# Layer 2's edge products and layer 3's dense products in float32r parts, layer 3's edge weights spread by PE

## The chip, the cores and the metric

The kernel runs on one core of one Trainium2 chip. Its engines (PE for matrix products, DVE for vectors, ACT for activations, POOL and SyncE, here for DMA) run their own instruction streams in order and meet only through semaphores; SyncE's queue issues nearly all plain DMAs, POOL's the indirect ones. The metric is device time in microseconds of one execution.

## What is computed

A layer norm with relu over x (100000 rows of 128), then a graph network of three convolutions over 25000 edges, each with relu and a batch norm over all rows, and x is added at the end. Layers 2 and 3 are of one kind:

```
def _graph_conv(x, src, dst, ew, Wrel, brel, Wroot, n):
    agg = segment_sum(ew[:, None] * x[src], dst, num_segments=n)
    return agg @ Wrel + brel + x @ Wroot
h = _bn(relu(_gcn_conv(xn, src, dst, ew, W1, b1, n)), g1, be1)          # 128 -> 256
h = _bn(relu(_graph_conv(h, src, dst, ew, Wrel2, brel2, Wroot2, n)), g2, be2)  # 256 -> 256
h = _bn(relu(_graph_conv(h, src, dst, ew, Wrel3, brel3, Wroot3, n)), g3, be3)  # 256 -> 128
```

## The kernel before

Five phases run one after the other behind a setup: `norm`, `l1`, `l2`, `l3`, `out`. In each, two works run side by side. The dense work takes all 100000 rows as 98 tiles of 1024 (columns in memory, channels on partitions): load, product with `Wroot` (batch norm folded into the weights at the end of the phase before), relu, statistics, store. Rows that receive edges are wrong there, and the edge work does them again: 49 chunks of 512 edges, sorted by destination. For a chunk it recomputes the source rows, weighs them (`sums`, L1279: times `cf`, the edge weights as one row copied to 128 partitions by DMA), adds up equal destinations with a scan, multiplies by `Wrel` (`rel`, L1212) and adds the destination's own product (`dst`, L1223).

The order on each engine is written by `pipeline` (L106). Every engine runs the same rounds of four turns. Each turn has a stage of every dense tile step, every second turn (the odd ones) also the edge steps; within a turn the order is that of the list handed to `side_by_side` (edges before dense), and within a work that of its stages. A stage is a pair (lag, step): with lag l a dense stage does tile T in turn T + l, an edge stage chunk c in turn 2c + 2l + 1. Dense works of layers 2 and 3 have `late` = 8 added to all lags, and their first eight tiles run at half speed from turn 0 on.

In layer 2's dense work (`dense_layer`, L969) SyncE loads a tile with lag 8 into one of four slots of `dn_hi` and first waits until the tile four before it has been multiplied (L987); products and relus have lag 9, the store 12. Products are in float32r parts there: DVE casts a piece to float32r (top, L1065) and subtracts it from the piece (rest, L1067), and PE multiplies top by top, rest by top and top by the weights' rest, three products for one. In layer 3 products are plain float32 with lag 8. PSUM has two banks for dense products, used in turn.

The edge work (`edge_layer`, L1075) has seven lags by layer (L1089): turn, src, sum, rel, dst, out are 1, 2, 3, 4, 5, 6 in layer 2 and 1, 1, 2, 2, 3, 4 in layer 3. SyncE loads what a source needs (`load_source`, L1123, lag src), the scan's rows (`load_rows`, L1130, lag sum) and the destinations' rows (`load_dst`, L1138, lag dst). In layer 2 `source_z` (L1271, DVE, lag turn) multiplies the loaded source rows `hsi` by the loaded inverse degrees `inv`; in layer 3 PE's `source` (L1190, lag src) reads `hsi`. `dst` waits for `load_dst`.

Of the kernel before, what the change touches and what calls it, by code (L numbers as in the profile page):

```python
# [23 lines left out]
FP = mybir.dt.float32  # L24
FR = mybir.dt.float32r
BF = mybir.dt.bfloat16
I32 = mybir.dt.int32
ALU = mybir.AluOpType
# [3 lines left out]
P = 128  # L32
# [159 lines left out]
def build(nc, x, src, dst, ew, prm, out):  # L192
# [47 lines left out]
    with keep:  # L240
# [5 lines left out]
        zero_row = sb("zero_row", [P, 2 * TC])  # L246
# [4 lines left out]
        wparts = [sb(f"wroot2_{n}", [C, 2, H1], FR) for n in ("top", "rest")]  # L251
# [10 lines left out]
        inv_c = sb("inv_deg_src_cols", [P, ET])  # L262
        rounds_first = sb("rounds_first", [1, 2, EI], I32)
        rounds_norm = sb("rounds_norm", [1, 3, EI], I32)
        ones = sb("ones", [P, 128])
# [3 lines left out]
        moments = sb("moments0", [C, TC])  # L269
# [7 lines left out]
        wroot[2], wfold[1] = front_sb("wroot2", [C, 2, H1]), front_sb("w1_fold", [C, 1, H1])  # L277
        mval = front_sb("map_values", [P, ET, 2])
        src_c = front_sb("src_cols", [P, ET], I32)
        ew_c = front_sb("weight_cols", [P, ET])  # L280
# [8 lines left out]
        with Phase(nc, "setup") as ph:  # L289
# [16 lines left out]
            above, count = ph.sb("above", [1, EI, DI - 1]), ph.sb("rounds", [1, 5, EI])  # L306
            pst, pst2, pst3, pst4 = ph.pb("ps", 1), ph.pb("ps2", 1), ph.pb("ps3", 1), ph.pb("ps4", 5)
# [661 lines left out]
        def dense_layer(ph, n, kb, mb, h_in, h_out, ps):  # L969
# [31 lines left out]
            def tensor(pe):  # L1001
                def products(i, j):
                    wait_use(pe, got[j], i, 16)
                    if split:
                        wait_use(pe, spl[j], i, 2 * kb * CH)
                    for u in range(per):
                        m, c = divmod(u, CH)

                        if u >= 2:
                            wait_use(pe, rl[j], i, per, u - 1)  # L1010
                        else:
                            i1, j1 = before(i, j, 1, NS)
                            wait_use(pe, rl[j1], i1, per, per - 1 + u)
                        o = ps[:, u % 2, 0:CW]
                        mc, cc = slice(m * C, (m + 1) * C), slice(c * CW, (c + 1) * CW)
                        terms = [(wf[:, k, mc], hi[:, j, k, cc]) for k in range(kb)]
                        if split:

                            w_top, w_rest = wparts
                            terms = [(a[:, k, mc], b[:, k, cc]) for k in range(kb) for a, b in  # L1020
                                     ((w_top, top[:, j % 2]), (w_top, rest[:, j % 2]), (w_rest, top[:, j % 2]))]
                        for t, (a, b) in enumerate(terms):
                            ins = pe.matmul(o, a, b, start=t == 0, stop=t == len(terms) - 1)  # L1023
                        ins.then_inc(mm[j], 1)

                return NS, [(ahead, products)], None

            def scalar(act):
                def relu(i, j):
                    wait_use(act, sto[j], i - 1, 16)  # L1030
                    wait_use(act, st[j], i - 1, per)
                    for u in range(per):
                        m, c = divmod(u, CH)
# [4 lines left out]
                return NS, [(ahead, relu)], None  # L1038

            def vector(dve):  # L1040
                def statistics(i, j):
                    for u in range(per):
                        m, c = divmod(u, CH)
                        wait_use(dve, rl[j], i, per, u + 1)
                        dve.sem_inc(gate, 1)
                        dve.bn_stats(stats[:, m, (i * NS + j) * CH + c, :], ho[:, j, m, c * CW:(c + 1) * CW]).then_inc(st[j], 1)  # L1046

                def end():
                    for j in range(NS):
                        dve.wait_ge(st[j], per * uses(NS, j))  # L1050

                return NS, [(ahead + 1, statistics)], end

            def vector_split(dve):
                def parts(i, j):


                    wait_use(dve, got[j], i, 16)
                    i2, j2 = before(i, j, 2, NS)
                    wait_use(dve, mm[j2], i2, per)  # L1060
                    for u in range(kb * CH):
                        k, c = divmod(u, CH)
                        cc = slice(c * CW, (c + 1) * CW)
                        x_u, top_u = hi[:, j, k, cc], top[:, j % 2, k, cc]
                        dve.tensor_copy(top_u, x_u).then_inc(spl[j], 1)  # L1065
                        wait_use(dve, spl[j], i, 2 * kb * CH, 2 * u + 1)
# [5 lines left out]
            return (dict(vector=vector_split, late=late), work) if split else work  # L1072


        def edge_layer(ph, n, ps, slots):  # L1075
# [17 lines left out]
            gate_l = ph.sem("ed_gate_load")  # L1093
# [6 lines left out]
            cf = ph.sb("ed_coef", [C, slots, CW])  # L1100
# [12 lines left out]
            if n == 2:  # L1113
                inv = ph.sb("ed_inv", [C, slots, CW])
                ag = ph.sb("ed_rel", [C, slots, 2, CW])
# [4 lines left out]
            BS, BD, BT, BG = 3, 5, 7, 2  # L1120

            def sync(sp):
# [40 lines left out]
                stages = [(l_src, load_source), (l_sum, load_rows), (l_dst, load_dst)]  # L1163
# [16 lines left out]
            def tensor(pe):  # L1180
# [30 lines left out]

                def rel(i, j):  # L1212

                    i1, j1 = before(i, j, 1, slots)
                    for m in range(mb):
                        wait_use(pe, rl_d[j1], i1, mb, m + 1)
                        for k in range(kb):
                            wait_use(pe, scn[j], i, kb, k + 1)
                            ins = pe.matmul(ps[:, BD + m, 0:CW], wrel[n][:, k, m * C:(m + 1) * C], se[:, j, k, :],
                                            start=k == 0, stop=k == kb - 1)  # L1220
                        ins.then_inc(mm_r[j], 1)

                def dst(i, j):  # L1223
                    i1, j1 = before(i, j, 1, slots)
                    wait_use(pe, in_c[j], i, 32)
                    if n == 3:
                        wait_use(pe, scn[j], i, kb)
                    for m in range(mb):
# [7 lines left out]
                        terms = [(wfold[n][:, k, mc], hd_in[:, j, k, :]) for k in range(kb)]  # L1236
                        if n == 3:
                            terms += [(wrel[n][:, k, mc], se[:, j, k, :]) for k in range(kb)]
# [19 lines left out]

                stages = [(l_dst, table(0))] if n < 3 else []
                stages += [(l_dst, dst)]  # L1260
                stages += [(l_dst, table(1))] if n == 2 else []
# [5 lines left out]
            def vector(dve):  # L1267
# [11 lines left out]
                def sums(i, j):  # L1279
                    wait_use(dve, in_b[j], i, 32)  # L1280
                    for k in range(kb):
                        wait_use(dve, aff[j], i, kb, k + 1)
                        dve.tensor_tensor(xa[:, j, k, :], xa[:, j, k, :], cf[:, j, :], ALU.mult).then_inc(msg[j], 1)
# [18 lines left out]
                stages = [(l_dst, statistics)]  # L1302
# [9 lines left out]
            def scalar(act):  # L1312
# [41 lines left out]
                stages = [(l_dst, table_out(0))] if n < 3 else []  # L1354
# [6 lines left out]
            return dict(sync=sync, gpsimd=gpsimd, tensor=tensor, vector=vector, scalar=scalar)  # L1361


        def fold(ph, n, blocks, groups, weight, folded, b_in, b_out, ps=None):
# [25 lines left out]
            def vector(dve):  # L1390
# [50 lines left out]
                if n == 1:  # L1441
                    w_top, w_rest = wparts
                    link(dve.tensor_copy(w_top[:, :, :], folded[:, :, :]))
                    link(dve.tensor_tensor(w_rest[:, :, :], folded[:, :, :], w_top[:, :, :].bitcast(FP), ALU.subtract))
# [140 lines left out]
        with Phase(nc, "l2") as ph:  # L1585
            ps = ph.pb("ps", 8)

            splitting, dense = dense_layer(ph, 2, 2, 2, h1, h2, ps)
            side_by_side(ph, DI, [splitting, edge_layer(ph, 2, ps, ES), dense],
# [30 lines left out]
```

## Time and profile before

| | us |
|---|---|
| median of three runs | 3828.66 (3805.29 to 3843.26) |
| the profiled execution | 3824.19 |
| its span, first to last instruction | 3822.4 |

| engine | busy us | share of the span |
|---|---|---|
| PE | 3067.8 | 80% |
| DVE | 2407.5 | 63% |
| ACT | 1848.3 | 48% |
| POOL | 1312.7 | 34% |

Layer 2's products run from 1395 to 2489 us, layer 3's from 2524 to 3283 us of the span. Read the table with care: busy time is an average over five phases with different limits, and a PE that is busy throughout isn't at its peak, as products overlap and their ends are modelled. What a step costs is read from the distance of starts in order of time. A "record" is one instruction as the profile shows it.

### The profile page before, as it was taken

What the parts mean: (1) busy time and instruction counts of PE and PEld (TensorE: products, weight loads), DVE (VectorE), ACT (ScalarE), POOL (GpSimd) and SP (SyncE); (2) the same over time, 40 slices, a digit from 0 to 9 for tenths busy, and PEclk for the clock granted to TensorE, in tenths of its full rate; (3) what the DMA queues carried; (4) which work ended last, traced back from release to release, by engine and by line L of the source; (5) the groups of instructions that cost most, each with busy time, mean ns of one, the idle gap of its engine ahead of it and who ended that gap; (6) DMA issues with size and microseconds to landing.
All of it is one profiled execution on the core that took longest, in us unless ns stands there. A gap on an engine that the chain in (4) does not pass through costs nothing. (4 is left out here: it accounts for less than half of the span.)

```text
span 3822.4 us, 48909 instructions
## 1 busy us (share of the span) xinstructions
PE 3067.8 (80%) x11465; PEld 1852.0 (48%) x11465; DVE 2407.5 (63%) x5337; ACT 1848.3 (48%) x3090; POOL 1312.7 (34%) x1194
## 2 busy tenths in 40 slices
PE   3565658889888859999999999959999999554543
PEld 2455534444444435666666666624444444333332
DVE  6576546777766768888888888844444444433332
ACT  4576735666655624555555555423433433233331
POOL 1444544545544322211211111022322322067576
PEclk9787879999999979999999999979999999755555
DMA  6586657888878759999999999769999999799997
GB/s 204 193 273 224 216 165 266 302 284 307 300 264 277 276 186 336 333 341 347 334 342 344 334 347 339 291 214 326 356 354 357 359 351 354 279 373 361 377 361 236
DMA packets 351689, 1154.88 MB, mean 302 GB/s; under 512 B 56410, under 2 KB 104051, under 8 KB 301443
## 3 DMA queue, kind: packets, MB, share of 16 engines
q1 hardware_dynamic: 285168, 1075.40, 75.8%
q0 software_dynamic: 62656, 77.70, 11.0%
q10 hardware_dynamic: 3794, 1.03, 0.1%
q8 instruction: 21, 0.34, 0.0%
q14 instruction: 50, 0.40, 0.0%
HBM read 638.65 MB, written 515.28 MB: 302 GB/s over the span
## 5 line engine op out<-in xcount | busy, mean ns | idle before, releaser
L1175 POOL DMA_INDIRECT l_ed_gathered<-agg_rows,pos_cols x392 | 410.6, 1048 | 1500.7 <-PE l_ps L1187 736.1
L1035 ACT ACTIVATE l_dn_ho<-l_ps,bias_fold 128x512 f32<-128x512 f32 x588 | 404.3, 688 | 493.8 <-PE l_ps L1023 477.9
L685 PE MATMUL l_ps<-l_dn_columns,w_fold 128*128 128x512 f32 x784 | 404.3, 641 | 104.9 <-ACT l_dn_ho L720 100.4
L1046 DVE BATCH_NORM_STATS2 bn_stats_all<-l_dn_ho 128x512 f32 (+1 forms) x588 | 370.7, 678 | 90.3 <-ACT l_dn_ho L1035 83.8
L1526 POOL DMA_INDIRECT out<-out_rows_dst,out_cols x196 | 305.2, 1557 | 284.1 <-DMA out<-out_od_ot 184.3
L609 PE MATMUL norm_ln_ps<-norm_ln_ho 128*128 128x130 f32 x1568 | 246.7, 317 | 189.3 <-ACT norm_ln_ho L597 98.8
L1023 PE MATMUL l_ps<-l_dn_hi,wroot_fold 128*128 128x512 f32 x784 | 349.8, 598 | 18.0 <-DMA l_dn_hi<-h_dense 18.0
L597 ACT ACTIVATE norm_ln_ho<-norm_ln_x,norm_ln_nbias,norm_ln_rstd 128x128 f32<-128x128 f32 x784 | 303.9, 480 | 113.1 <-DVE norm_ln_nbias L550 101.1
L1547 PE MATMUL out_ps<-ident,out_od_hi 128*128 128x128 f32 x784 | 192.1, 426 | 189.6 <-ACT out_od_hi L1535 186.8
L1023 PE MATMUL l_ps<-l_dn_top,wroot_top 128*128 128x512 f32 x784 | 329.4, 420 | 18.3 <-DVE l_dn_rest L1067 17.5
L798 POOL DMA_INDIRECT l_ed_src_rows<-h_rows,src_cols x196 | 206.0, 1051 | 372.5 <-PE l_ps L880 307.8
L609 PEld LDWEIGHTS norm_ln_ps<-norm_ln_ho 128*128 128x128 f32 x1568 | 226.3, 226 | 209.8 <-ACT norm_ln_ho L597 108.1
L1300 DVE BATCH_NORM_STATS2 bn_stats_all<-l_ed_ho 128x512 f32 (+1 forms) x147 | 97.1, 686 | 343.8 <-ACT l_ed_ho L1352 343.7
L1023 PE MATMUL l_ps<-l_dn_rest,wroot_top 128*128 128x512 f32 x784 | 309.8, 395 | 0.0
L1023 PE MATMUL l_ps<-l_dn_top,wroot_rest 128*128 128x512 f32 x784 | 306.3, 391 | 0.0
L720 ACT ACTIVATE l_dn_ho<-l_ps,bias_fold 128x512 f32<-128x512 f32 x392 | 260.8, 694 | 69.9 <-PE l_ps L685 47.0
L1240 PE MATMUL l_ps<-l_ed_hd,wroot_fold 128*128 128x512 f32 x588 | 292.6, 620 | 0.0
L639 POOL DMA_INDIRECT h_rows<-map_values,out_cols x196 | 190.2, 970 | 283.3 <-issue 210.8
L1067 DVE TENSOR_TENSOR l_dn_rest<-l_dn_hi,l_dn_top 128x512 fp32r<-128x512 f32 x392 | 271.6, 693 | 13.4
L1563 DVE TENSOR_TENSOR out_od_ot<-out_ps,out_od_xt 128x512 f32<-128x512 f32 x196 | 135.5, 692 | 227.7 <-PE out_ps L1547 216.7
L685 PEld LDWEIGHTS l_ps<-l_dn_columns,w_fold 128*128 128x128 f32 x784 | 139.3, 198 | 287.6 <-ACT l_dn_ho L720 194.8
L1547 PEld LDWEIGHTS out_ps<-ident,out_od_hi 128*128 128x128 f32 x784 | 153.2, 223 | 228.8 <-ACT out_od_hi L1535 169.2
(215 smaller groups left out, 5444.6 us busy)
## 6 DMA issues: line engine op xcount, KB each, us to landing
h_dense<-l_dn_ho SPq DMA_DIRECT2D x196, 1024.0 KB
l_dn_hi<-h_dense SPq DMA_DIRECT2D x196, 1024.0 KB, 9.8
l_dn_rows<-h_rows SPq DMA_DIRECT2D x98, 520.0 KB
h_rows<-norm_ln_ho SPq DMA_DIRECT2D x97, 520.0 KB
h_dst<-l_ed_ho SPq DMA_DIRECT2D x98, 512.0 KB
l_ed_hd<-h_dst SPq DMA_DIRECT2D x98, 512.0 KB
h_dense<-l_dn_ho SPq DMA_DIRECT2D x98, 512.0 KB, 8.8
out_od_hi<-h_dense SPq DMA_DIRECT2D x98, 512.0 KB
```

What stands on the lines that cost most here:

```text
L597: ins = act.activation(ho[:, j, g, 0:C], xt[:, j, g, :], ACT.Relu, bias=nb[:, j, g:g + 1], scale=rs[:, j, g:g + 1])
L609: ins = pe.matmul(ps[:, 0, 0:TC], ho[0:rows, j, g, 0:C], ho[0:rows, j, g, :], start=first and g == 0, stop=final and g == G - 1, skip_grou ...
L685: pe.matmul(ps[:, 2 + u % 2, 0:CW], wfold[1][:, 0, m * C:(m + 1) * C], hc[:, j % 2, c * CW:(c + 1) * CW], start=True, stop=True).then_inc( ...
L720: act.activation(ho[:, j, m, c * CW:(c + 1) * CW], ps[:, 2 + u % 2, 0:CW], ACT.Relu, bias=bfold[1][:, m:m + 1]).then_inc(rl[j], 1)
L1023: ins = pe.matmul(o, a, b, start=t == 0, stop=t == len(terms) - 1)
L1035: act.activation(ho[:, j, m, c * CW:(c + 1) * CW], ps[:, u % 2, 0:CW], ACT.Relu, bias=bf[:, m:m + 1]).then_inc(rl[j], 1)
L1046: dve.bn_stats(stats[:, m, (i * NS + j) * CH + c, :], ho[:, j, m, c * CW:(c + 1) * CW]).then_inc(st[j], 1)
L1067: dve.tensor_tensor(rest[:, j % 2, k, cc], x_u, top_u.bitcast(FP), ALU.subtract).then_inc(spl[j], 1)
L1175: pool.indirect_dma_start(tg[:, j, g, :], None, tab[n - 1][:, :], bass.IndirectOffsetOnAxis(ap=pos_c[:, t:t + 1], axis=0)).then_inc(gat[j] ...
L1240: ins = pe.matmul(o, a, b, start=False, stop=t == len(terms) - 1, skip_group_check=n == 2)
L1526: pool.indirect_dma_start(out[:, :], bass.IndirectOffsetOnAxis(ap=out_c[0:rows, t:t + 1], axis=0), rows_dst[0:rows, t, :], None, compute_o ...
L1547: ins = pe.transpose(ps[0:P, bank0 + (j % 2) * banks + b, g * C:(g + 1) * C], hi[:, j, e:e + P], ident[:, :])
```

## The change

- Layer 3's dense products are in float32r parts too, and layer 2's edge products (`rel`, `dst`). The weights' parts are made in `fold`.
- The tops are cast by ACT (`tops`, between relus; `sum_top`, `hd_top`), the rests by DVE in place, over the loaded piece (`rests`, `sum_rest`, `hd_rest`). Dense tops and rests have lag 9, dense products and relus 11 (from 9 in layer 2 and 8 in layer 3), statistics 12, stores 14. Dense loads stay at 8.
- `hd_top` and `hd_rest` come one chunk ahead of `dst` and stand behind the dense work in the list of layer 2; `load_dst` of layer 2 moves one chunk earlier.
- Layer 3's edge weights are no longer loaded as a row: DVE copies four columns (`weights`), PE turns them with `ident` into PSUM (`spread`), and `sums` reads them there.
- Buffers `ones`, `zero_row`, `moments0` and `weight_cols` change the stretch of memory they live in; this is left out below.

```diff
 # dense_layer
-            spl = ph.slots("dn_split", NS)
-            split = n == 2
-            ahead = late + split
+            tp, spl = ph.slots("dn_top", NS), ph.slots("dn_rest", NS)
+            split = True
+            ahead = late + 3 * split
-                top, rest = (ph.sb(f"dn_{x}", [C, 2, kb, W], FR) for x in ("top", "rest"))
+                top, rest = ph.sb("dn_top", [C, 2, kb, W], FR), hi.bitcast(FR)
...
+                def tops(c):
+                    def cast(i, j):
+                        if c == 0:
+                            wait_use(act, got[j], i, 16)
+                        i2, j2 = before(i, j, 2, NS)
+                        wait_use(act, mm[j2], i2, per, per - CH + c + 1)
+                        for k in range(kb):
+                            cc = slice(c * CW, (c + 1) * CW)
+                            act.activation(top[:, j % 2, k, cc], hi[:, j, k, cc], ACT.Copy).then_inc(tp[j], 1)
+                stages = []
+                for u in range(per):
+                    stages.append((ahead, relu(u)))
+                    if split and u >= per - CH:
+                        stages.append((late + 1, tops(u - per + CH)))
...
-                        dve.tensor_copy(top_u, x_u).then_inc(spl[j], 1)
-                        dve.tensor_tensor(rest[:, j % 2, k, cc], x_u, top_u.bitcast(FP), ALU.subtract).then_inc(spl[j], 1)
-                return NS, [(late, parts)], None
+                def rests(i, j):
+                    for c in range(CH):
+                        for k in range(kb):
+                            cc = slice(c * CW, (c + 1) * CW)
+                            wait_use(dve, tp[j], i, kb * CH, c * kb + k + 1)
+                            dve.tensor_tensor(rest[:, j, k, cc], hi[:, j, k, cc], top[:, j % 2, k, cc].bitcast(FP), ALU.subtract).then_inc(spl[j], 1)
+                return NS, [(ahead + 1, statistics)] + ([(late + 1, rests)] if split else []), end
 # edge_layer
-                    sp.dma_start(cf[:, j, :], line(r_ew, k)).then_inc(in_b[j], 16)
+                    if n == 2:
+                        sp.dma_start(cf[:, j, :], line(r_ew, k)).then_inc(in_b[j], 16)
-                stages = [(l_src, load_source), (l_sum, load_rows), (l_dst, load_dst)]
+                stages = [(l_src, load_source), (l_sum, load_rows), (l_dst - (n == 2), load_dst)]
+                def products(parts, top, rest, k, m):
+                    mc = slice(m * C, (m + 1) * C)
+                    return [(w[:, k, mc], b[:, k, :]) for w, b in ((parts[0], top), (parts[0], rest), (parts[1], top))]
 # rel
-                            wait_use(pe, scn[j], i, kb, k + 1)
+                            wait_use(pe, s_rs[j], i, kb, k + 1)
+                            for t, (a, b) in enumerate(products(wrel_parts, s_top, s_rest, k, m)):
 # dst
+                    else:
+                        wait_use(pe, d_rs[j], i, kb)
+                            terms = [x for k in range(kb) for x in products(wparts[2], d_top, d_rest[:, j], k, m)]
+                def spread(i, j):
+                    wait_use(pe, msg[j], i - 1, kb)
+                    wait_use(pe, cwc[j], i)
+                    for g in range(EG):
+                        ins = pe.transpose(ps[:, BW[j], g * P:(g + 1) * P], cw[:, j, g:g + 1].broadcast_to([P, C]), ident[:, :])
+                stages += [(l_src, spread)] if n == 3 else []
+                stages = [(l_rel, sum_rest)] if n == 2 else []
+                stages += [(0, weights)] if n == 3 else []
+                stages = [(l_rel, sum_top), (l_dst, table_out(0))] if n < 3 else []
+            def vector_parts(dve):
+                def hd_rest(i, j):
+                    for k in range(kb):
+                        wait_use(dve, d_tp[j], i, kb, k + 1)
+                        dve.tensor_tensor(d_rest[:, j, k, :], hd_in[:, j, k, :], d_top[:, k, :].bitcast(FP), ALU.subtract).then_inc(d_rs[j], 1)
+                return slots, [(l_dst - 1, hd_rest)], None
+            def scalar_parts(act):
+                return slots, [(l_dst - 1, hd_top)], None
 # fold
+                if n in (1, 2):
+                    for (w_top, w_rest), w in ((wparts[n + 1], folded), (wrel_parts, wrel[2]))[:3 - n]:
 # l2
-            side_by_side(ph, DI, [splitting, edge_layer(ph, 2, ps, ES), dense],
+            edges, edges_ahead = edge_layer(ph, 2, ps, ES)
+            side_by_side(ph, DI, [edges, dense_layer(ph, 2, 2, 2, h1, h2, ps), edges_ahead],
```

## Rows read from the trace of the kernel before

**Rows 1.** Busy us by stretch: length, PE, PEld, DVE, ACT, POOL; clock, DMA, GB/s
```profile
1997.20:2041.00 43.80, 43.80 (x165) 28.28 (x164) 38.64 (x65) 23.41 (x37) 8.56 (x8) 1.00 0.95 345
...
2500.00:2530.26 30.26, 7.92 (x19) 4.54 (x20) 12.47 (x32) 1.37 (x2) 7.64 (x8) 0.55 0.33 101
...
2711.82:2742.08 30.26, 30.26 (x83) 13.73 (x82) 13.65 (x18) 12.20 (x18) 8.71 (x8) 1.00 1.01 355
```

**Rows 2.** Instructions of line 1219: count, ns (min/median/max), first and last start
```profile
L1219 PE MATMUL l_ps<-l_ed_sum,wrel x392: 592/592/595, 1442.3 to 2472.5; 128*128 128x512 f32 x196
```

**Rows 3.** PE in order of time, layer 2: start, duration, line, tiles, count
```profile
2000.63 0.39 PE L1023 MATMUL l_ps<-l_dn_top,wroot_top 128*128 128x512 f32 x1
...
2005.90 0.39 PE L1023 MATMUL l_ps<-l_dn_top,wroot_rest 128*128 128x512 f32 x1
...
2006.66 0.39 PE L1235 MATMUL l_ps<-l_ed_mask,ones_row 1*128 1x512 bf16 x1
...
2013.62 3.60 PE L1219 MATMUL l_ps<-l_ed_sum,wrel 128*128 128x512 f32 x8
```

**Rows 4.** SyncE's queue in order of time, the same stretch
```profile
2000.98 0.35 SPq L989 DMA_DIRECT2D l_dn_hi<-h_dense  x1
...
2002.86 0.35 SPq L1128 DMA_DIRECT2D l_ed_inv<-row_inv_deg_src  x1
...
2022.90 0.35 SPq L989 DMA_DIRECT2D l_dn_hi<-h_dense  x1
```

**Rows 5.** DVE in order of time, the same stretch
```profile
2004.48 0.69 DVE L1067 TENSOR_TENSOR l_dn_rest<-l_dn_hi,l_dn_top 128x512 fp32r<-128x512 f32 x1
2005.09 2.47 DVE L1046 BATCH_NORM_STATS2 bn_stats_all<-l_dn_ho 128x512 f32 x4
...
2012.98 0.69 DVE L1274 TENSOR_TENSOR l_ed_hs<-l_ed_hs,l_ed_inv 128x512 f32<-128x512 f32 x1
...
2018.00 2.44 DVE L1046 BATCH_NORM_STATS2 bn_stats_all<-l_dn_ho 128x512 f32 x4
```

**Rows 6.** Longest waits, 1600 to 2400 us: total us, times, longest
```profile
DVE l_ed_hs L1274 <- DMA l_ed_inv<-row_inv_deg_src: 28.4, 24, 2.0
```

**Rows 7.** SyncE's queue and DVE in order of time, start of layer 2
```profile
1384.54 1.29 SPq L989 DMA_DIRECT2D l_dn_hi<-h_dense  x3
...
1405.01 0.92 SPq L1128 DMA_DIRECT2D l_ed_inv<-row_inv_deg_src  x1
...
1390.10 0.43 DVE L1065 CAST l_dn_top<-l_dn_hi 128x512 fp32r<-128x512 f32 x1 [5.43 <-DMA l_dn_hi<-h_dense]
...
1413.60 0.69 DVE L1274 TENSOR_TENSOR l_ed_hs<-l_ed_hs,l_ed_inv 128x512 f32<-128x512 f32 x1 [8.64 <-DMA l_ed_inv<-row_inv_deg_src]
```

**Rows 8.** PE in order of time, steady layer 3
```profile
2705.48 7.03 PE L1023 MATMUL l_ps<-l_dn_hi,wroot_fold 128*128 128x512 f32 x16
2712.44 0.39 PE L1235 MATMUL l_ps<-l_ed_mask,ones_row 1*128 1x512 bf16 x1
...
2716.30 0.60 PE L1203 MATMUL l_ps<-ident,l_ed_gathered 128*128 128x128 f32 x4
...
2720.61 7.03 PE L1023 MATMUL l_ps<-l_dn_hi,wroot_fold 128*128 128x512 f32 x16
```

**Rows 9.** PE in order of time, start of layer 3 (in brackets: idle before)
```profile
2524.21 8.52 PE L1023 MATMUL l_ps<-l_dn_hi,wroot_fold 128*128 128x512 f32 x16 [10.64 <-DMA l_dn_hi<-h_dense]
...
2542.13 6.36 PE L1023 MATMUL l_ps<-l_dn_hi,wroot_fold 128*128 128x512 f32 x8 [5.08 <-DMA l_dn_hi<-h_dense]
```

**Rows 10.** SyncE's queue in order of time, layer 3
```profile
2628.96 0.36 SPq L993 DMA_DIRECT2D h_dense<-l_dn_ho  x1
...
2631.75 0.49 SPq L1141 DMA_DIRECT2D l_ed_hd<-h_dst  x1
```

**Rows 11.** ACT's groups by form: count, busy us, mean ns, idle before
```profile
L1327 ACT ACTIVATE l_ed_xa<-l_ed_ho_src,bn_shift,bn_scale 128x512 f32<-128x512 f32 x196 | 147.6, 801 | 0.0
...
L1334 ACT ACTIVATE l_ed_rel<-l_ps 128x512 f32<-128x512 f32 x98 | 57.9, 590 | 44.5 <-PE l_ps L1219 40.2 <-issue 4.3
```

More of the change, by code:

```diff
@@ L1028, in scalar, with relu, evict @@
             def scalar(act):
[L1029 to L1033, printed above, removed]
+                def relu(u):
+                    m, c = divmod(u, CH)
+                    def evict(i, j):
+                        if u == 0:
+                            wait_use(act, sto[j], i - 1, 16)
+                            wait_use(act, st[j], i - 1, per)
                         wait_use(act, mm[j], i, per, u + 1)
@@ L1050, in end @@
                         dve.wait_ge(st[j], per * uses(NS, j))
[L1052 to L1064, printed above, removed]
-                        dve.tensor_copy(top_u, x_u).then_inc(spl[j], 1)
-                        wait_use(dve, spl[j], i, 2 * kb * CH, 2 * u + 1)
-                        dve.tensor_tensor(rest[:, j % 2, k, cc], x_u, top_u.bitcast(FP), ALU.subtract).then_inc(spl[j], 1)
-                return NS, [(late, parts)], None
+                def rests(i, j):
[5 more added lines that the diff above has]
+                return NS, [(ahead + 1, statistics)] + ([(late + 1, rests)] if split else []), end
             work = dict(sync=sync, tensor=tensor, scalar=scalar, vector=vector, late=late)
-            return (dict(vector=vector_split, late=late), work) if split else work
+            return work
         def edge_layer(ph, n, ps, slots):
@@ L1114, in edge_layer @@
                 inv = ph.sb("ed_inv", [C, slots, CW])
+                s_top, s_rest, d_top = (ph.sb(f"ed_{x}", [C, kb, CW], FR) for x in ("sum_top", "sum_rest", "hd_top"))
+                d_rest = hd_in.bitcast(FR)
+                s_tp, s_rs, d_tp, d_rs = (ph.slots(f"ed_{x}", slots) for x in ("sum_top", "sum_rest", "hd_top", "hd_rest"))
                 ag = ph.sb("ed_rel", [C, slots, 2, CW])
@@ L1235, in dst @@
                         pe.matmul(o, ones_row[:, :], mk[:, j, :], start=n != 2, stop=False, skip_group_check=n == 2)
[L1236 to L1237 removed]
+                        if n == 2:
+                            terms = [x for k in range(kb) for x in products(wparts[2], d_top, d_rest[:, j], k, m)]
+                        else:
+                            terms = [(wfold[n][:, k, mc], hd_in[:, j, k, :]) for k in range(kb)]
                             terms += [(wrel[n][:, k, mc], se[:, j, k, :]) for k in range(kb)]
@@ L1352, in dst_relu, with sum_top @@
                         act.activation(ho_d[:, j, m, :], ps[:, BD + m, 0:CW], ACT.Relu, bias=b[:, m:m + 1]).then_inc(rl_d[j], 1)
-                stages = [(l_dst, table_out(0))] if n < 3 else []
+                def sum_top(i, j):
+                    i1, j1 = before(i, j, 1, slots)
+                    wait_use(act, mm_r[j1], i1, mb)
+                    for k in range(kb):
+                        wait_use(act, scn[j], i, kb, k + 1)
+                        act.activation(s_top[:, k, :], se[:, j, k, :], ACT.Copy).then_inc(s_tp[j], 1)
+                stages = [(l_rel, sum_top), (l_dst, table_out(0))] if n < 3 else []
                 stages += [(l_dst, dst_relu)]
@@ L1359, in scalar, with hd_top @@
                 return slots, stages, None
-            return dict(sync=sync, gpsimd=gpsimd, tensor=tensor, vector=vector, scalar=scalar)
+            def vector_parts(dve):
+                def hd_rest(i, j):
+                    for k in range(kb):
+                        wait_use(dve, d_tp[j], i, kb, k + 1)
+                        dve.tensor_tensor(d_rest[:, j, k, :], hd_in[:, j, k, :], d_top[:, k, :].bitcast(FP), ALU.subtract).then_inc(d_rs[j], 1)
+                return slots, [(l_dst - 1, hd_rest)], None
+            def scalar_parts(act):
+                def hd_top(i, j):
+                    i1, j1 = before(i, j, 1, slots)
+                    wait_use(act, in_c[j], i, 32)
+                    wait_use(act, mm_d[j1], i1, mb)
+                    for k in range(kb):
+                        act.activation(d_top[:, k, :], hd_in[:, j, k, :], ACT.Copy).then_inc(d_tp[j], 1)
+                return slots, [(l_dst - 1, hd_top)], None
+            work = dict(sync=sync, gpsimd=gpsimd, tensor=tensor, vector=vector, scalar=scalar)
+            return (work, dict(vector=vector_parts, scalar=scalar_parts)) if n == 2 else work
         def fold(ph, n, blocks, groups, weight, folded, b_in, b_out, ps=None):
```

57 lines of the change are left out of this document (35 added, 22 removed).

## The prediction

> **What bounds the kernel now.** I read the stretches first, then each engine in order of time over one repeat of layers 2 and 3, then the waits, and the starts of both layers for what an interrupted queue costs. In steady layer 2 PE is busy in all of 43.80 us at the full clock, with DMA at 0.95; in steady layer 3 PE is busy in all of 30.26 us and DMA is at 1.01 [rows 1]. So both layers repeat at PE's pace with DMA close behind; every other engine has room, and the reader is to see that no DMA, SyncE or DVE wait reaches PE there. One repeat holds two dense tiles and one edge chunk, 21.92 us in layer 2 (2000.98 to 2022.90 [rows 4]) and 15.13 us in layer 3 (2705.48 to 2720.61 [rows 8]).
>
> That PE never waits depends on how far SyncE runs ahead. I count in turns, as `pipeline` does: each engine passes turns s = 0, 1, 2 ...; a stage with lag l does dense tile T in turn T + l, and edge chunk c in turn 2c + 2l + 1; edge work is in odd turns, ahead of the odd dense tile. SyncE's dense load (L985 to L989, lag 8) has four slots, so in turn s it loads tile s - 8 and waits for the product of tile s - 12. Product lag 9 in layer 2 makes that PE's turn s - 3: SyncE is three turns ahead (four in layer 3, product lag 8). The trace shows it: the even load starts at 2000.98 [rows 4], 0.35 us after PE left the odd tile at 2000.63 [rows 3], and right behind it in the same queue come this chunk's source loads (2002.86 the second), which DVE uses at 2012.98, in PE's next odd turn [rows 5]. That is already just in time: 24 times in 800 us DVE waited for exactly that load, 2.0 us at most [rows 6].
>
> **The change, part by part.** *Parts of products.* L1219 has 49 x 2 x 2 = 196 products and 392 records, so a plain product is two passes [rows 2]; eight records take 3.60 us with a 0.59 us tail [rows 3], 0.43 us a pass, 0.86 a product. A float32r product repeats every 0.229 us (2000.63 to 2005.90 in 23 steps [rows 3]), three are 0.69: 0.17 less. Layer 2's chunk has eight products to convert, 1.4 us a repeat; layer 3's two tiles have eight, 1.4 us. Perfetto Trace Analysis in the Trainium skill (Engine Utilization, its footnote) lets a two-pass fp32 product cost twice a plain one; the rows show 0.86 against 0.229, almost four times. By the page's ratio three parts would cost 0.23 us more than one product, and the change would lose 1.8 us a repeat in each layer, some 180 us in all; the measured durations decide, so I take the gain.
>
> *Splitting.* DVE loses eight casts a repeat in layer 2 and gains four subtractions (0.61 us each, 2004.48 to 2005.09 [rows 5]); in layer 3 it gains eight. ACT gains twelve copies a repeat in layer 2 and eight in layer 3. A copy from SBUF without scale isn't in the trace: it lies between the copy from PSUM, 0.590, and the scaled one from SBUF, 0.801 [rows 11]; 0.65 is my value, nearer the plain copy. ACT then works 11.7 + 7.8 of 21.9 us in layer 2, and 6.1 + 5.2 of 15.1 in layer 3 [rows 1, 11]: covered, though where an odd tile meets the next even one ACT falls behind by about a product group (the second rival).
>
> *Edge weights.* Layer 3 drops one 256 KB broadcast load a chunk, 4.8% of its 5.4 MB (355 GB/s for 15.13 us [rows 1, 8]), one SyncE issue, and gains four turns on PE (at most 0.60, as [rows 8] shows for four; 0.5 taken) and a DVE copy of 4 columns, at nothing beside DVE's idle half [rows 1]. *Folds, buffers.* Two more casts and subtractions at the layer switches, together under 2 us; buffers that move cost nothing, as no instruction of theirs changes.
>
> *Lags.* This is the part that sets my forecast. Dense products move from lag 9 (layer 2) and 8 (layer 3) to 11, the load stays at 8 and `dn_hi` keeps four slots. SyncE's load in turn s now waits for PE's turn s - 1, so everything queued behind it is issued two turns (layer 3: three) later against PE. No edge lag in SyncE follows, but for `load_dst` in layer 2.
>
> In layer 2 `load_source` of chunk c is in SyncE's turn 2c+5, behind the dense load of turn 2c+4, which now waits until PE has finished turn 2c+3. Its consumer `source_z` (L1274) is in DVE's turn 2c+3. DVE stops there until PE is through that whole turn and the load has landed. Queued behind it on DVE, in order: the sums, the statistics and rests of a tile, and last `hd_rest` of chunk c - 3, for which PE's `dst` in turn 2c+5 waits. That closes a loop of one repeat, by which each term follows the other:
> - from the end of PE's odd tile to the issue of the second source load: 0.35 + 1.88 = 2.23 us [rows 3, 4];
> - to its landing: 8.6 us, from 1405.01 to DVE's start at 1413.60 at the start of layer 2, where the queue wasn't full [rows 7]; below, 5.6 us (first of three loads on an empty queue, 1384.54 to 1390.10 [rows 7]); above, 10.1 (2002.86 to 2012.98 under full load [rows 4, 5]). I take 8.6, the same load with as many bytes around it;
> - DVE: 2012.98 to 2020.44 for source, sums and statistics, four rests 2.44, two `hd_rest` 1.22: 11.2 us with the semaphore [rows 5];
> - PE from `dst` to the end of the odd tile: 2006.66 to 2017.06 is 10.4, less 1.4, plus 24 products at 0.229 = 5.5: 14.5 us [rows 3];
> - the clock: it falls where PE idles (0.55 granted over the stretch in which layer 3 starts, between full 2.4 and half 1.2 GHz), and the first products after it are slow: 16 records took 8.52 us instead of 7.03 after 10.64 us of idling, eight took 6.36 instead of 3.6 after 5.08 [rows 1, 8, 9]. 1.5 to 2.7, I take 2.1.
>
> Sum 38.6 us a repeat, 16.7 more than now. The load's wait has this form from SyncE's turn 20 on (before, the half-speed start leaves more room), for chunks 8 to 48: 41 x 16.7 = 685 us.
>
> In layer 3 `load_source` and `load_dst` are in the same turn as their consumers on PE, and were four turns early. Now `load_dst` is issued behind the even load, when PE has only one even tile (2.75 us) left before `dst` stops for it, and behind `dst` PE holds the weights' spread, the source products and the odd tile. The loop: issue 0.35 to the dense load and 0.63 to the store (a third of 1.88 [rows 4]), then of four gaps that add to 2.79 [rows 10] three stay, 2.1: together 3.1; landing 8.6; `dst` to the end of source 8.17 [rows 8]; spread 0.5; tile 2.75; clock 2.1. Sum 25.2, 10.1 more than now, for 42 chunks: 424 us.
>
> Small terms: some 12 unstalled repeats save 1.4 us, two longer drains cost 8, the folds 2: together -7. The sum is 3824 + 685 + 424 - 7 = 4926 us, against the profiled run's own 3824.19 (its span is 3822.4, 1.8 around it); the median of the runs shown is 4 us higher, which I leave out.
>
> **The rivals.** *On the other side: the change does what it says.* PE would take 20.5 in layer 2 and 14.3 in layer 3, DMA 0.95 of 21.9 = 20.8 and 95% of 15.13 = 14.4; so 1.1 and 0.7 us over 49 repeats, 3736 us. It decides only if SyncE stays ahead. Against it: in layer 2 DVE's 11.2 and PE's 14.5 alone exceed 21.9, so even a load that lands at once doesn't open the loop; in layer 3 the landing would have to take under 1 us.
> *ACT eats the gain and nothing else happens.* Behind an odd tile's third product group ACT would have one relu, four copies and two more for `hd_top` queued before the next tile's relu, some 5 us against 4.1 us of PE work on two banks: about 1 us a repeat back, with the DMA bound in layer 3: 3824 - 20 - 34 = 3770 us. It needs the same escape from the loops.
> *The landing is short.* Stretched repeats leave the queue drained. At 5.6 us of landing and 1.5 for the clock layer 2 repeats in 35.0 and layer 3 in 21.6: 3824 + 537 + 273 - 7 = 4627. DMA: Bandwidth & Descriptors in the Trainium skill (Anatomy of one DMA, given for GpSimd's path) has 2.0 us plus bytes at 436 GB/s; for the 2.62 and 2.75 MB that SyncE issues up to the awaited load that would land 2.5 and 3.1 us sooner than I take, an estimate from that page of some 4700 us in all; the runs of before show nothing so fast with stores beside the loads.
> *Only layer 2's loop closes*, layer 3 gains as meant: 3824 + 685 - 34 = 4475. For it: layer 3's loop holds no DVE chain; against: nothing else lies between B's end and `dst`.
>
> **How the numbers follow.** Forecast 0.62; landing short 0.16; one loop only 0.07; longer than the upper bound 0.07; as meant or within ACT's price 0.08. With 10.1 for the landing and 2.7 for the clock the repeats are 40.7 and 27.3: 3824 + 771 + 512 - 7 = 5100, the upper end. The lower end takes in the one-loop case, 4475. The likeliest's own range is 4627 to 5100. About 1% is what a measurement of this kernel can tell from no change: faster 0.05, same 0.03, slower 0.92.
>
> **What would show it.** In the changed kernel's profile PE should be idle some 15 us a repeat in layer 2 ahead of L1240's line, ended by DVE's rest of `hd`, and DVE some 20 us ahead of `source_z`, ended by the DMA of the inverse degrees; in layer 3 PE idle some 9 us ahead of the mask product, ended by a DMA; the clock below 1.0 in both; the SyncE queue's waits headed by the dense load for PE. Wrong would be: PE busy throughout, source loads issued a turn before PE ends the odd tile, or float32r records spaced over 0.29 us.

## The result, and the profile after

| | before | after |
|---|---|---|
| median of ten runs, us | 3811.33 | 5038.44 |
| ratio after to before | | 1.321 (95% interval 1.3167 to 1.3253) |
| profiled execution, us | 3824.19 | 5049.18 |
| its span, us | 3822.4 | 5047.4 |

The kernel became 32% slower; 4926 us had been forecast, in a range of 4475 to 5100. Of the 1225 us between the two spans, 751 lie between layer 2's first and last dense product (1395.0 to 2483.7 us before, 1394.7 to 3234.1 after), 464 between those of layer 3 (2524.2 to 3282.9, and 3284.3 to 4507.3) and 10 between the two. One of the ten runs after took 7976 us at a granted clock of 0.438; it is a slow one, and the ratio leaves it out.

The page of the changed kernel, busy time by engine and the granted clock in 40 slices (tenths of 2.4 GHz):

```profile
PE 3218.5 (64%) x12445; PEld 2107.7 (42%) x12445; DVE 2601.0 (52%) x5586; ACT 2329.8 (46%) x4070; POOL 1287.1 (26%) x1194
PEclk9777999999888778787787877897788777775555
```

No engine is busy more than two thirds of the time, and from layer 2 on no slice is at the full clock (the one 9 there, where layer 3 starts, is 0.94). Two repeats of each layer by stretch (columns as in [rows 1], which these two lines answer):

```profile
2022.51:2103.22 80.71, 47.26 (x182) 33.77 (x181) 36.41 (x56) 35.47 (x61) 7.64 (x8) 0.79 0.55 185
3704.63:3756.32 51.69, 33.75 (x107) 18.81 (x107) 23.36 (x36) 19.85 (x35) 7.95 (x8) 0.80 0.59 198
```

Where PE was busy throughout and DMA at 0.95 to 1.01, both now stand still for much of a repeat. A repeat in layer 2, the mean of 39 between first mask products, went from 21.93 to 39.62 us, one in layer 3 (38) from 15.13 to 26.75.

**Layer 2's loop in order of time.** PE (start, duration, line; in brackets the idle time before and what ended it):

```profile
2005.55 0.58 PE L1258 MATMUL l_ps<-l_ed_mask,ones_row 1*128 1x512 bf16 x1 [14.50 <-issue]
...
2016.55 0.39 PE L1023 MATMUL l_ps<-l_dn_top,wroot_top 128*128 128x512 f32 x1
...
2022.15 0.39 PE L1023 MATMUL l_ps<-l_dn_top,wroot_top 128*128 128x512 f32 x1
...
2046.28 0.60 PE L1258 MATMUL l_ps<-l_ed_mask,ones_row 1*128 1x512 bf16 x1 [16.81 <-DVE l_ed_hd L1422]
```

SyncE's queue in the same stretch:

```profile
2022.51 0.35 SPq L990 DMA_DIRECT2D l_dn_hi<-h_dense  x1
...
2024.34 0.65 SPq L1144 DMA_DIRECT2D l_ed_inv<-row_inv_deg_src  x1
...
2063.34 0.35 SPq L990 DMA_DIRECT2D l_dn_hi<-h_dense  x1
```

DVE in the same stretch:

```profile
2004.17 1.28 DVE L1422 TENSOR_TENSOR l_ed_hd<-l_ed_hd,l_ed_hd_top 128x512 fp32r<-128x512 f32 x2
...
2034.99 0.69 DVE L1307 TENSOR_TENSOR l_ed_hs<-l_ed_hs,l_ed_inv 128x512 f32<-128x512 f32 x1 [22.02 <-DMA l_ed_inv<-row_inv_deg_src]
...
2044.76 1.28 DVE L1422 TENSOR_TENSOR l_ed_hd<-l_ed_hd,l_ed_hd_top 128x512 fp32r<-128x512 f32 x2
```

Read them as one ring. PE leaves the odd tile at 2022.15; 0.36 us later SyncE may load the even tile, at 2024.34 it issues the second source load; it lands at 2034.99, where DVE has stood for 22.02 us; DVE's turn ends with the rests of `hd` at 2046.04; 0.24 us later PE begins `dst`, having stood for 16.81 us. In [rows 3] and [rows 4] SyncE's even load followed PE's odd tile just as closely, but what it then issued was for DVE's next odd turn; here DVE already stands for it.

The first bracket above says `issue`, which means that the profile names nothing that PE waited for. It is the same wait: the rests of `hd` end at 2005.45, and PE begins 0.10 us later. Of the 41 stalls of layer 2, 19 name DVE and 22 `issue`, and in all of them PE begins 0.10 to 0.27 us after those rests.

The ring in two parts, the wait from the dense load to `dst` and PE's work from `dst` to the next dense load (columns as in [rows 1]):

```profile
2022.51:2046.28 23.77, 6.11 (x29) 4.44 (x27) 11.16 (x17) 9.07 (x17) 0.00 (x0) 0.74 0.87 303
2046.28:2063.34 17.06, 17.06 (x64) 12.13 (x65) 7.04 (x12) 8.64 (x14) 3.82 (x4) 0.87 0.11 15
```

DMA is at 0.87 while PE mostly waits and at 0.11 while PE works: what went on side by side before now goes on in turn.

The longest waits of the whole run (total us, times, longest):

```profile
DVE l_ed_hs L1307 <- DMA l_ed_inv<-row_inv_deg_src: 879.0, 46, 22.3
...
PE l_ps L1258 <- DMA l_ed_mask<-row_neg_edge: 387.9, 44, 10.2
...
PE l_ps L1258 <- DVE l_ed_hd L1422: 296.7, 19, 17.1
```

The first was 28.4 us in 800 us of layer 2, 2.0 at most [rows 6]. SyncE's own waits, 2000 to 2104 us:

```profile
SPq L990 <- PE l_ps L1023: 94.0, 3, 33.1
```

**Layer 3.** PE:

```profile
3716.54 0.60 PE L1258 MATMUL l_ps<-l_ed_mask,ones_row 1*128 1x512 bf16 x1 [8.84 <-DMA l_ed_mask<-row_neg_edge]
...
3726.39 0.79 PE L1023 MATMUL l_ps<-l_dn_top,wroot_top 128*128 128x512 f32 x1
...
3742.03 0.60 PE L1258 MATMUL l_ps<-l_ed_mask,ones_row 1*128 1x512 bf16 x1 [9.05 <-DMA l_ed_mask<-row_neg_edge]
```

SyncE's queue:

```profile
3704.63 0.33 SPq L990 DMA_DIRECT2D l_dn_hi<-h_dense  x1
...
3707.80 0.34 SPq L1158 DMA_DIRECT2D l_ed_hd<-h_dst  x1
3708.33 0.25 SPq L1159 DMA_DIRECT2D l_ed_mask<-row_neg_edge  x1
...
3729.93 0.33 SPq L990 DMA_DIRECT2D l_dn_hi<-h_dense  x1
```

The mask, the second load of `load_dst`, is issued 3.70 us behind the dense load and lands 8.21 us later; there PE, idle for 8.84 us, starts `dst` at once. No DVE or ACT wait stands in this ring; in the first mask product of [rows 8] there was no wait at all.

### The profile page after: what moved, and what is told of

Its sections match the earlier page's. It is cut to its first block and busy times, and to the rows that moved or that the text cites. A ratio compares the mean times of both kernels' runs of the same rounds, so it can differ in the third digit from the quotient of the medians.

```text
span 5047.4 us, 52467 instructions
## 1 busy us (share of the span) xinstructions
PE 3218.5 (64%) x12445; PEld 2107.7 (42%) x12445; DVE 2601.0 (52%) x5586; ACT 2329.8 (46%) x4070; POOL 1287.1 (26%) x1194
## 5 line engine op out<-in xcount | busy, mean ns | idle before, releaser
L1192 POOL DMA_INDIRECT l_ed_gathered<-agg_rows,pos_cols x392 | 386.2, 985 | 2702.9 <-PE l_ps L1204 1432.8
L1258 PE MATMUL l_ps<-l_ed_mask,ones_row 1*128 1x512 bf16 x147 | 83.5, 568 | 1036.2 <-DMA l_ed_mask<-row_neg_edge 387.9
L1078 DVE TENSOR_TENSOR l_dn_hi<-l_dn_hi,l_dn_top 128x512 fp32r<-128x512 f32 x784 | 493.1, 684 | 153.9 <-ACT l_dn_top L1050 105.6
L1402 ACT ACTIVATE l_ed_ho<-l_ps,bias_fold 128x512 f32<-128x512 f32 x147 | 101.2, 689 | 1020.2 <-PE l_ps L1265 1020.2
L1023 PE MATMUL l_ps<-l_dn_top,wroot_top 128*128 128x512 f32 x1176 | 499.4, 425 | 42.6 <-ACT l_dn_ho L1037 40.1
L1307 DVE TENSOR_TENSOR l_ed_hs<-l_ed_hs,l_ed_inv 128x512 f32<-128x512 f32 x49 | 33.9, 693 | 879.0 <-DMA l_ed_inv<-row_inv_deg_src 879.0
L1050 ACT ACTIVATE l_dn_top<-l_dn_hi 128x512 fp32r<-128x512 f32 x784 | 447.8, 624 | 59.2 <-DMA l_dn_hi<-h_dense 59.2
L1023 PE MATMUL l_ps<-l_dn_top,wroot_rest 128*128 128x512 f32 x1176 | 465.9, 396 | 0.0
L1023 PE MATMUL l_ps<-l_dn_hi,wroot_top 128*128 128x512 f32 x1176 | 465.4, 396 | 0.0
L1023 PEld LDWEIGHTS l_ps<-l_dn_top,wroot_top 128*128 128x128 f32 x1176 | 221.7, 189 | 154.4 <-ACT l_dn_ho L1037 68.7
```

The source lines that it names most:

```text
L1050: act.activation(top[:, j % 2, k, cc], hi[:, j, k, cc], ACT.Copy).then_inc(tp[j], 1)
L1078: dve.tensor_tensor(rest[:, j, k, cc], hi[:, j, k, cc], top[:, j % 2, k, cc].bitcast(FP), ALU.subtract).then_inc(spl[j], 1)
L1192: pool.indirect_dma_start(tg[:, j, g, :], None, tab[n - 1][:, :], bass.IndirectOffsetOnAxis(ap=pos_c[:, t:t + 1], axis=0)).then_inc(gat[j] ...
```

## The experiments

My theory: SyncE's dense load waits for a product that now comes only one turn before, everything queued behind it comes late, and in both layers the late edge load closes a ring over PE. Rivals: the new work on ACT, DVE or PE holds the layers; the lag is harmless. Every group of runs had its own runs of the kernel before, whose median went from 3769 to 3811 us, so ratios are compared. Repeats are means of 38 or 39 between first mask products, as above.

**The lag alone, in the kernel before.** Nothing new is computed; layer 3's dense products only stand three turns later.

```
-            ahead = late + split
+            ahead = late + split + 3 * (n == 3)
```

> The kernel before with one number changed: layer 3's dense products (with relus, statistics, stores) lag 11 instead of 8; no parts, no spread, no new operation. Theory (the lag alone costs layer 3 its time): SyncE's load of the destinations follows PE's odd tile by 4 us, lands after 8.6, PE works 8.2 to the end of source and 3.5 on the odd tile, 2 us for the clock: some 26 us a repeat instead of 15.1: 42 x 11 = 460 us, ratio 1.12. Rival (what holds layer 3 are the new operations): ratio 1.00.

Measured 1.136 (1.1313 to 1.1407). PE in layer 3 of this run:

```profile
3097.74 0.60 PE L1235 MATMUL l_ps<-l_ed_mask,ones_row 1*128 1x512 bf16 x1 [10.58 <-DMA l_ed_mask<-row_neg_edge]
...
3108.09 7.03 PE L1023 MATMUL l_ps<-l_dn_hi,wroot_fold 128*128 128x512 f32 x16
...
3124.66 0.60 PE L1235 MATMUL l_ps<-l_ed_mask,ones_row 1*128 1x512 bf16 x1 [9.54 <-DMA l_ed_mask<-row_neg_edge]
```

Layer 3 repeats in 27.35 us, layer 2 in its 21.9. The new wait is there without float32r parts, ACT's copies or the spread: the lag alone costs layer 3 as much as the whole change did. For layer 2 the lag wasn't tried by itself; the runs below move its loads instead.

**The edge loads earlier, one layer at a time.** The changed kernel; only the turn in which SyncE issues the loads moves, by one chunk. Layer 2:

```
-                stages = [(l_src, load_source), (l_sum, load_rows), (l_dst - (n == 2), load_dst)]
+                stages = [(l_src - (n == 2), load_source), (l_sum, load_rows), (l_dst - (n == 2), load_dst)]
```

> The changed kernel, but SyncE issues load_source of layer 2 one chunk (two turns) earlier, right behind the dense load that waits for PE's turn 2c+1 instead of 2c+3; nothing else moves. My theory (the load issued too late closes a loop over DVE and PE): the load lands some 10 us before DVE needs it, layer 2's repeat falls from 39.5 to 20.5 to 22 us, clock 1.0 there, layer 3 stays at 26.8: 5038 - 41 x 18 = about 4300 us. Rival (layer 2 is held by ACT's new copies, by DVE's subtractions in place or by their waits): the repeat stays above 30 us and the time above 4650.

Measured 1.1633 (1.1597 to 1.1669), 4386 us; layer 2 repeats in 24.5 us, layer 3 stays at 26.9. A stretch of layer 2:

```profile
2000.00:2044.00 44.00, 42.05 (x177) 30.93 (x175) 34.68 (x52) 33.75 (x58) 9.68 (x8) 0.98 0.90 288
```

PE is busy again with all of ACT's and DVE's new work in place. So the ring had held layer 2 at 39.6 us; but 24.5 us isn't the 20.5 to 22 I expected, and something else was left. Layer 3:

```
-                stages = [(l_src, load_source), (l_sum, load_rows), (l_dst - (n == 2), load_dst)]
+                stages = [(l_src - (n == 3), load_source), (l_sum - (n == 3), load_rows), (l_dst - 1, load_dst)]
```

> The changed kernel, but SyncE issues layer 3's three edge loads (source, rows, destinations) one chunk earlier; layer 2 unchanged. My theory: the destinations' rows are there when PE comes to dst, the repeat falls from 26.8 to 14.3 to 15.1 us: 5038 - 42 x 12 = about 4535 us. Rival (layer 3 is held by ACT's copies between two PSUM banks, or by the spread of the weights on PE and its copy on DVE): the repeat stays above 20 us and the time above 4750.

Measured 1.196 (1.1922 to 1.1997), 4507 us; layer 3 repeats in 14.74 us, layer 2 in 39.8. So neither the spread nor the copies had held layer 3 at 26.8 us.

**DVE's chain.** Layer 2's dense statistics read 16 of 512 columns.

```
-  ... ho[:, j, m, c * CW:(c + 1) * CW] ...
+  ... ho[:, j, m, c * CW:c * CW + (16 if n == 2 else CW)] ...
```

> The changed kernel, with layer 2's dense statistics over 16 instead of 512 columns (most of that work is left out). DVE is idle half of layer 2. Theory (DVE's chain from the landed source load to the rests of hd lies on the loop): the four statistics of the odd tile, 2.4 us, shrink to about 0.4, and the repeat falls by that: 41 x 2.0 = 80 us less, ratio 1.30 where the changed kernel has 1.32. Rival (DVE's busy time costs nothing as it idles half the time): no change, 1.32.

Measured 1.3019 (1.2963 to 1.3075); layer 2 repeats in 37.47 us, 2.15 less. DVE:

```profile
2001.97 0.69 DVE L1307 TENSOR_TENSOR l_ed_hs<-l_ed_hs,l_ed_inv 128x512 f32<-128x512 f32 x1 [20.11 <-DMA l_ed_inv<-row_inv_deg_src]
...
2006.88 0.38 DVE L1067 BATCH_NORM_STATS2 bn_stats_all<-l_dn_ho 128x16 f32 x4
...
2009.57 1.28 DVE L1422 TENSOR_TENSOR l_ed_hd<-l_ed_hd,l_ed_hd_top 128x512 fp32r<-128x512 f32 x2
```

Four statistics take 0.38 us instead of 2.45, and the repeat gives back these 2.07 us in full, though DVE idles 20.11 us in the one shown. So an engine that idles half the time was on the ring: its statistics, which stand between the landing and PE's wait, cost their full time.

**What the landing is made of.** Even tiles' stores (`store(0)` below, `store(1)` being the odd ones') move one turn earlier, so that only the dense load is ahead of the edge loads.

```
...
-                return NS, [(late, load), (ahead + 3, store)], end
+                return NS, [(late, load), (ahead + 2, store(0)), (ahead + 3, store(1))], end
```

> The changed kernel, with the store of each even dense tile issued one turn earlier, behind the odd dense load, so that only the dense load stands between PE's odd tile and the chunk's edge loads in SyncE's queue (1 MB less ahead of them in layer 2, 0.5 MB less in layer 3). It asks what the landing, the one mis-sized term, is made of. Theory (the bytes ahead in the queue, some 310 GB/s in that stretch): layer 2's landing falls from 9.5 to about 6.1 us, layer 3's from 8.6 to 6.9, and an issue of 0.55 us goes from each: 41 x 4.0 + 42 x 2.2 = 255 us less, ratio 1.255 where the changed kernel has 1.321. Rival (a latency that the bytes ahead don't change): only the issue's 0.55 us goes, 41 + 42 times, ratio 1.31.

Measured 1.2747 (1.2688 to 1.2805), between the two. SyncE's queue, and DVE behind it:

```profile
2397.63 0.35 SPq L990 DMA_DIRECT2D l_dn_hi<-h_dense  x1
2398.18 0.35 SPq L1146 DMA_DIRECT2D l_ed_hs<-h_src  x1
2398.72 0.33 SPq L1148 DMA_DIRECT2D l_ed_inv<-row_inv_deg_src  x1
```

```profile
2405.39 0.69 DVE L1311 TENSOR_TENSOR l_ed_hs<-l_ed_hs,l_ed_inv 128x512 f32<-128x512 f32 x1 [17.27 <-DMA l_ed_inv<-row_inv_deg_src]
```

Here the load lands 6.67 us after its issue. Over 36 repeats the median landing fell from 9.46 to 7.19 us in layer 2 with 1 MB less ahead, from 8.56 to 7.77 in layer 3 with 0.5 MB less; I had expected 3.4 and 1.7 us less. Repeats: 36.57 and 24.87 us. The bytes ahead are part of the landing, less than I thought; the larger part stays when these are gone, with the dense load still ahead.

**Dense products one turn earlier.**

```
-            ahead = late + 3 * split
+            ahead = late + 2 * split
```

> The changed kernel with dense products (and relus, statistics, stores) one turn earlier: lag 10 instead of 11, so SyncE's dense load waits for PE's turn s - 2 instead of s - 1; edge loads unmoved. My theory: in layer 2 the loop still closes, but now from the end of PE's even tile, over issue 2.2, landing 9.5 and DVE 10 (source, sums, statistics, four rests) to the next even tile 5.5: about 28 us a repeat; in layer 3 destinations come 12.6 us after PE's even tile, PE has 13.8 us to do: open, 14.3 to 15.5 us. Sum 5038 - 41 x 11.5 - 42 x 11.8 = about 4070 us. Rival (the lag only moves work, the new operations hold it): over 4700 us.

Measured 1.167 (1.1632 to 1.1709), 4397 us instead of 4070. Layer 2 repeats in 28.88 us, as expected; layer 3 in 20.50, where I had it open. Layer 3's PE, then ACT, then DVE:

```profile
3418.27 0.79 PE L1023 MATMUL l_ps<-l_dn_top,wroot_top 128*128 128x512 f32 x1
...
3425.13 0.79 PE L1023 MATMUL l_ps<-l_dn_top,wroot_top 128*128 128x512 f32 x1 [3.51 <-DVE l_dn_hi L1078]
```

```profile
3423.05 1.14 ACT L1050 ACTIVATE l_dn_top<-l_dn_hi 128x512 fp32r<-128x512 f32 x2
```

```profile
3423.70 1.29 DVE L1078 TENSOR_TENSOR l_dn_hi<-l_dn_hi,l_dn_top 128x512 fp32r<-128x512 f32 x2 [0.32 <-ACT l_dn_top L1050]
```

ACT's tops stand between the relus of PE's current tile; with lag 10 the rests made from them belong to the very next tile, and PE waits for ACT and DVE at each even tile. I had followed the loads and not this chain. So lag 11 isn't idle room: it takes ACT's and DVE's chain off PE's path, and the turn it needs is taken from SyncE's lead.

**Both moves of loads together, and what was late next.**

> Both moves of the edge loads together, the rest as in the changed kernel. My theory: both loops open and what is left is the change as it was meant, with DMA and ACT close behind: 3740 to 3800 us, just under the kernel before (3811). Rival (a second hold behind the loads, in ACT or DVE): over 3950 us. Nothing else differs, so what it saves must be the sum of the two single moves if the loops are independent.

Measured 1.0297 (1.0266 to 1.0328), 3875 us: not the 3740 to 3800 expected. The single moves had saved 0.158 and 0.125 of the time before, together 0.283; both save 0.291, the sum to within the noise, so the rings are independent. Layer 3 repeats in 14.73 us, layer 2 in 24.36: 22.0 in about half the repeats, 25 to 29 in most others. A long one, SyncE's queue, ACT and PE:

```profile
2009.36 0.33 SPq L994 DMA_DIRECT2D h_dense<-l_dn_ho  x1
...
2024.07 0.35 SPq L990 DMA_DIRECT2D l_dn_hi<-h_dense  x1
```

```profile
2028.93 1.26 ACT L1037 ACTIVATE l_dn_ho<-l_ps,bias_fold 128x512 f32<-128x512 f32 x2 [2.04 <-DMA h_dense<-l_dn_ho]
```

```profile
2009.01 0.39 PE L1258 MATMUL l_ps<-l_ed_mask,ones_row 1*128 1x512 bf16 x1
...
2029.67 0.50 PE L1023 MATMUL l_ps<-l_dn_top,wroot_top 128*128 128x512 f32 x1 [3.00 <-ACT l_dn_ho L1037]
```

The store issued at 2009.36 is the last of a burst (SyncE issues a whole repeat's transfers between 2002.08 and 2009.36) and ACT waits for it 19.6 us later, to write that slot of `ho` again: stores have the lag of products plus 3, so they lost SyncE's lead too. Two more runs follow it up; the first:

```
-                return NS, [(late, load), (ahead + 3, store)], end
+                return NS, [(late, load), (ahead + 3 - split, store)], end
```

> Both edge loads early, and besides the dense stores of layers 2 and 3 leave one turn earlier (two turns behind their product instead of three). In the run with both loads early, layer 2 repeated in 22.0 us or in 25 to 29 us, and in the long ones ACT waited for a dense store to land before it could write its buffer again. Theory: the store is the next transfer that came too close to its user when SyncE lost its lead; now all repeats take 22.0 us: 41 x 2.2 = 90 us less, ratio to the kernel before 1.00 to 1.01. Rival: the whole repeat's transfers leave in one burst and some other of them comes late in its place (the odd dense load, last in the burst): ratio over 1.02.

Measured 1.0006 (0.9987 to 1.0026): level with the kernel before. Layer 2 repeats in 21.96 us, the long repeats are gone. The second also gives `hd_top` to DVE, which casts and subtracts in `hd_rest`:

```
...
+                        dve.tensor_copy(d_top[:, k, :], hd_in[:, j, k, :]).then_inc(d_tp[j], 1)
...
-            return (work, dict(vector=vector_parts, scalar=scalar_parts)) if n == 2 else work
+            return (work, dict(vector=vector_parts)) if n == 2 else work
```

> As the run with early edge loads and stores, and in layer 2 DVE instead of ACT casts the destinations' rows to float32r (hd_top). Theory: the 22.0 us repeat is PE's 20.5 and 1.5 us of waiting for ACT, which has four tops, two of them hd_top's, between the odd tile's last relu and the even tile's first; without hd_top there ACT is in time: 20.8 to 21.4 us a repeat, ratio 0.98 to 0.995. Rival: DMA, busy 0.95 in layer 2, holds 22 us: ratio 1.00 to 1.01, as without this move.

Measured 0.9931 (0.99 to 0.9961), 3748 us beside 3778: 0.7% under the kernel before. Layer 2 repeats in 21.38 us on average, in 20.9 where nothing waits, against 21.96. Layers 2 and 3 of this run by stretch:

```profile
1997.20:2041.00 43.80, 42.98 (x186) 31.76 (x185) 38.58 (x62) 33.44 (x57) 9.30 (x9) 1.00 1.01 370
2700.00:2744.16 44.16, 44.09 (x160) 25.89 (x159) 35.13 (x55) 29.78 (x51) 11.92 (x12) 1.00 0.97 349
```

Waits in layer 2, 1600 to 2400 us (total us, times, longest), of the first of the two runs, then of the second:

```profile
PE l_ps L1023 <- ACT l_dn_ho L1037: 30.7, 36, 0.9
```

```profile
PE l_ps L1279 <- ACT l_ed_rows L1391: 9.1, 9, 2.3
...
DVE l_ed_hs L1307 <- DMA l_ed_inv<-row_inv_deg_src: 58.3, 31, 2.9
```

The theory holds: PE's wait for ACT's dense relus, which came in nearly every repeat, is gone. The rival isn't settled. DMA is at 1.01 in the stretch above, but the run without this move has 0.99 to 1.00 as well, at 21.96 us a repeat, so the share doesn't show a bound. PE's waits that are left come to 15.5 us in these 800, mostly for ACT's table rows and the rests of `hd`, while DVE waits for `inv`. That late loads make the repeats over 20.9 us is likely, and not shown.

## Why the prediction was right, and where it was off

**The mechanism held.** SyncE one turn ahead instead of three or four, DVE standing for the inverse degrees, PE for the rests of `hd` in layer 2 and for a DMA in layer 3: each line that the prediction asked for is in the profile, with the waits it gave (20, 15 and 9 us; the means over the stalled repeats are 20.7, 15.4 and 9.3). It had put PE's wait in layer 2 ahead of the product with `hd`; it stands ahead of the mask product, the first of `dst`. The stalled repeats of layer 2 were the 41 that it counted. What is shown by runs, not argued: in layer 3 the lag alone does it (1.136), moving the loads alone takes back nine tenths of it in both layers together (1.321 to 1.0297), and DVE's chain lies on layer 2's ring (2.15 us back for 2.07 taken).

**The terms, per repeat**, in us; measured are medians over 36 repeats from rows like those above. Each stretch ends at the next dense load's issue, so PE's term holds the 0.35 us to that load and the clock.

| term | forecast | measured |
|---|---|---|
| layer 2: dense load to second source load | 1.88 | 1.82 |
| landing | 8.6 | 9.46 |
| DVE with its semaphore | 11.2 | 11.2 |
| PE, clock, to the dense load | 16.95 | 17.09 |
| sum | 38.6 | 39.6 |
| layer 3: dense load to mask load | 2.75 | 3.71 |
| landing | 8.6 | 8.56 |
| PE, clock, to the dense load | 13.87 | 14.57 |
| sum | 25.2 | 26.8 |

The forecast was 123 us short of the profiled run's 5049. One third, 40 us, is layer 2's ring, 0.86 of its 1.0 us a repeat in the landing, the mis-sized term: I took it from the start of the layer [rows 7], while in the loop it swung between 8.5 and 11.0 us. Another 40 us is layer 3. Its steady ring is 1.6 us over the forecast, 67 us for 42 repeats; the layer's start and the first and last stalled repeats cost less and take some 27 of them back. Of the 1.6 us, 0.96 stands between the two loads, and most of that is an issue that the prediction left out: its 2.75 us end at the load of `hd`, the last of [rows 10], but `dst` also waits for the mask, issued 0.66 us behind it (median). To `hd` it is 3.06 us. The rest is the clock, which cost more. The same stretch of PE without a stall, in the run with both loads early, takes 15.04 us in layer 2 and 11.71 in layer 3 (there the mask product starts at 2902.87, the dense load at 2914.58), so the clock cost 2.05 and 2.86 us where I took 2.1 for both. The last 43 us are my small terms: instead of -7 they came to about +36, 10 at the switch of layers and the rest at the start and the end of layer 2. At the start chunks repeat in 20.4 to 21.8 us instead of 16.4, as PE waits 3.66 us ahead of `dst`; I had looked for gains there only. Why the landing swings, and why the issues up to `hd` took 0.3 us longer, the runs leave open.

**The rivals.** "Only layer 2's loop closes" fell: layer 3 closed with no DVE chain in it. A short landing didn't come. ACT's price, about 1 us a repeat in layer 2, was right in size: 21.96 us with ACT's `hd_top`, 20.9 without, where nothing waits. "As meant" at 3736 us left out a step that the prediction should have asked for: once the loads are in time, what is late next? It was the dense store. Even with that mended and ACT relieved, the gain is 0.7% of the time, not the 2.3% between 3824 and 3736: layer 2 comes to 21.4 us and layer 3 to 14.74, where 20.8 and 14.4 had been reckoned.

## What to carry to other kernels

When a stage's lag grows, count again how many turns ahead of it the loading queue runs: with a fixed number of slots every turn given to the consumer is taken from the queue, and all that is queued behind the waiting load, other works' loads and stores among it, is late by as much. Follow each such transfer to its user and add up the ring; a gain on the busiest engine is worth nothing while a ring is longer than its work. And when one ring is opened, look for the next transfer that lost the same lead before pricing the gain.

## What the runs showed of the hardware

- **Landing time is only in part the bytes ahead.** 1 MB less ahead took 2.27 us from layer 2's landing, 0.5 MB less took 0.79 from layer 3's. From the dense load's issue to the landing of `inv`, some 2.6 MB later, passed 11.3 us (1.82 and 9.46); with 1.6 MB, 8.3 (1.14 and 7.19). The Trainium skill (DMA: Bandwidth & Descriptors, Anatomy of one DMA, for GpSimd's path) gives 2.0 us plus bytes at 436 GB/s for one transfer: by it an estimate of 8.0 and 5.6 us, 3.3 and 2.7 us under the runs, which decide. Its 2.3 us per MB is not far from the 2.8 between the two runs (2.95 us for 1.05 MB, one issue among it). What differs is the fixed part: 2.0 us there, 4 to 5 us by the runs.
- **DMA's busy share isn't its rate.** In the run with both loads early a stretch of layer 2 shows 0.94 at 306 GB/s (below), the kernel before 0.94 at 343 in the same stretch, and stretches of 43.8 us show 0.95 at 345 for the kernel before [rows 1] and 1.01 at 370 for the best run. What made the difference wasn't tried.

```profile
1800.00:1900.00 100.00, 92.09 (x384) 67.63 (x383) 78.58 (x120) 73.84 (x127) 21.76 (x18) 0.97 0.94 306
```

- **The clock's price per stall.** The mask product takes 0.60 us after a stall of 16.81 us and 0.39 without one: PE starts at the lower of the two levels, 1.2 and 2.4 GHz, and comes back while it works (0.87 granted over PE's 17.06 us in layer 2 from 2046.28, 0.82 over its 14.29 us in layer 3 from 3742.03). That cost 2.05 us a repeat in layer 2, where idling was longer and float32r products came first, and 2.86 in layer 3, where it was shorter and float32 products came first; which of the two makes the difference wasn't tried.
